# Attention scores of two batches from bf16 stacks in an eight-core transformer block

### What is the reference?

```python
xn = layernorm(x)                                   # x: (32, 256, 128) f32
h = layernorm(xn) * ln1_g + ln1_b
q, k, v = split(h @ in_proj_w.T + in_proj_b)        # 16 heads of 8
scores = einsum('bhqd,bhkd->bhqk', q, k) / sqrt(8) + mask   # causal, relative positions
o = softmax(scores) @ v
y = xn + o @ out_w.T + out_b
s = y + relu(layernorm2(y) @ w1.T + b1) @ w2.T + b2
g = silu(sigmoid(xr @ W_r.T) * (square(relu(xk @ W_k.T)) @ W_v.T))   # xr, xk: shifted mixes of xn
out = x + s * g
```

### What was edited?

For the third and fourth batch, queries and keys are split into three bf16 parts (high, middle, low), by ScalarE and GpSimd. The parts go to DRAM, and from there into stacks of 48 rows for each head: the products of high, middle and low parts that matter are the rows of one contraction. The other 80 rows of the stacks are filled with zeros by DMA behind the constants. The scores of groups 8 to 15 are then bf16 products over 128 rows, one head after the other, and their masked keys go away. Some operations move to other steps, an addition of the second layer norm moves from VectorE to GpSimd, the third unit of turned scores of the last two groups takes a score bank, and the products behind the last step are put in another order.

```diff
+        parts = sb("parts", [128, 2, PARTS, 2, SEQ], BF16)
+        qst = sb("qst", [128, 2, HEADS, SEQ], BF16)
+        kst = sb("kst", [128, 2, HEADS, SEQ], BF16)
+        def unit_bank(g, i):
+            if i == 2 and g >= ALL_GROUPS - 2:
+                return f"psS{g - (ALL_GROUPS - 2)}"
+            return f"psB{i % 2}"
...
+            def fill_rows(n):
+                for stack in (qst, kst):
+                    shape = [TILE - STACK, HEADS * SEQ // 512, 512]
+                    sp.dma_start(stack[STACK:TILE, n].rearrange("p (a h) q -> p a (h q)", h=2),
+                                 idle[STACK:TILE].unsqueeze(1).to_broadcast(shape)).then_inc(s_stack[n], 16)
+            def store_part(n, c, made):
+                sp.wait_ge(made, n + 1)
+                for i in range(2):
+                    sp.dma_start(parts_dram[n, i, c].rearrange("d h q -> h d q"),
+                                 parts[:, n, c, i]).then_inc(s_pout[n][c], 16)
...
+            def load_keys(n, c):
+                sp.wait_ge(s_pout[n][c], 16 * 2)
+                part = parts_dram[n, 1, c:c + 1].rearrange("c d h q -> c d (h q)")
+                sp.dma_start(kst[stack_rows(c), n], part.to_broadcast(
+                    [PARTS - c, HEAD_DIM, HEADS * SEQ])).then_inc(s_stack[n], 16)
...
+            sp.wait_ge(s_idle, 1)
+            fill_rows(0)
+            fill_rows(1)
+            build_stack(0)
+            build_stack(1)
...
+            def remains(n):
+                pool.wait_ge(s_whole, 2 * n + 2)
+                pool.wait_ge(s_hi, n + 1)
+                if n:
+                    pool.wait_ge(s_mid, n)
+                nc.gpsimd.tensor_tensor(rest[:], whole[:, n], parts[:, n, 0], ALU.subtract).then_inc(s_rest, 1)
+            def low(n):
+                pool.wait_ge(s_mid, n + 1)
+                nc.gpsimd.tensor_tensor(parts[:, n, 2], rest[:], parts[:, n, 1], ALU.subtract).then_inc(s_low, 1)
...
             def power2(b):
+                pool.wait_ge(s_mv2, b + 1)
+                nc.gpsimd.tensor_scalar(lnb[:, 0], mv2[:, :, 1], EPS, 0.0, ALU.add, ALU.add).then_inc(s_var2, 1)
...
+                if s == 4:
+                    remains(0)
                 if s == 5:
                     square(0)
                 if s == 6:
-                    keys_apart(2)
+                    differences(1)
                 if s == 7:
-                    differences(1)
+                    remains(1)
                 if s == 8:
+                    low(1)
                     without_down(0)
                 if s == 10:
-                    keys_apart(3)
-                if s == 11:
                     square(1)
...
+            def high(n):
+                act.wait_ge(s_whole, 2 * n + 2)
+                nc.scalar.activation(parts[:, n, 0], whole[:, n], ACT.Copy).then_inc(s_hi, 1)
+            def middle(n):
+                act.wait_ge(s_rest, n + 1)
+                nc.scalar.activation(parts[:, n, 1], rest[:], ACT.Copy).then_inc(s_mid, 1)
...
+            def stacked_scores(g, n, grp):
+                for j in range(GROUP):
+                    ps = claim_scores(g, j)
+                    h = GROUP * j + grp
+                    nc.tensor.matmul(ps[:, 0:TILE], qst[:, n, h, 0:TILE], kst[:, n, h, 0:TILE], start=True, stop=True)
+                    nc.tensor.matmul(ps[:, TILE:SCORES], qst[:, n, h, TILE:SEQ], kst[:, n, h, :], start=True,
+                                     stop=True).then_inc(s_sps, 1)
...
             for i in range(UNITS):
                 turn_scores(g, i)
+            weigh_values(2 * LAST + 1)
             turn_middle(LATE)
-            weigh_values(2 * LAST + 1)
             up(LATE, 0)
+            attend(LAST)
             up(LATE, 1)
-            attend(LAST)
             down_half(LATE, 0)
```

More of the change, by code:

```diff
@@ L47 @@
 UNITS = 3
+STACKED = range(2, BATCHES)
+PARTS = 3
+STACK = PARTS * (PARTS + 1) // 2 * HEAD_DIM
 SQUARE = 32
@@ L145, in gated_block @@
         gate = sb("gate", [128, BATCHES, SEQ])
-        qT = sb("qT", [128, BATCHES, SEQ])
-        kT = sb("kT", [128, BATCHES, SEQ])
-        kM = sb("kM", [128, BATCHES, GROUPS, SEQ])
+        qT = sb("qT", [128, 2, SEQ])
+        kT = sb("kT", [128, 2, SEQ])
+        kM = sb("kM", [128, 2, GROUPS, SEQ])
+        whole = sb("whole", [128, 2, 2, SEQ])
+        rest = sb("rest", [128, 2, SEQ])
+        parts = sb("parts", [128, 2, PARTS, 2, SEQ], BF16)
+        qst = sb("qst", [128, 2, HEADS, SEQ], BF16)
+        kst = sb("kst", [128, 2, HEADS, SEQ], BF16)
+        parts_dram = nc.dram_tensor("parts_dram", (2, 2, PARTS, HEAD_DIM, HEADS, SEQ), BF16).ap()
         score = sb("score", [128, 2, GROUP, SCORES])
@@ L196, in gated_block @@
         s_vps, s_v = sem("s_vps"), sem("s_v")
+        s_whole, s_hi, s_rest, s_mid, s_low = sem("s_whole"), sem("s_hi"), sem("s_rest"), sem("s_mid"), sem("s_low")
+        s_pout = [[sem(f"s_pout{b}_{c}") for c in range(PARTS)] for b in STACKED]
+        s_stack = [sem(f"s_stack{b}") for b in STACKED]
         s_dx, s_xk, s_xr = sem("s_dx"), sem("s_xk"), sem("s_xr")
@@ L242, in gated_block @@
         MIX_K_BANK = ["psP", "psP"]
-        MIX_R_BANK = ["psQ", "psB1"]
+        MIX_R_BANK = ["psB1", "psB1"]
         MIX_Y_BANK = ["psQ", "psB1"]
@@ L280, in store_half, with stack_rows, load_queries, build_stack @@
                 sp.dma_start(ov[b, :, t], yo[:, b % 2, t]).then_inc(s_out[b], 16)
+            def fill_rows(n):
[8 more added lines that the diff above has]
+                                 parts[:, n, c, i]).then_inc(s_pout[n][c], 16)
+            def stack_rows(c):
+                first = (0, 3, 5)[c] * HEAD_DIM
+                return slice(first, first + (PARTS - c) * HEAD_DIM)
+            def load_keys(n, c):
[3 more added lines that the diff above has]
+                    [PARTS - c, HEAD_DIM, HEADS * SEQ])).then_inc(s_stack[n], 16)
+            def load_queries(n, c):
+                sp.wait_ge(s_pout[n][PARTS - 1 - c], 16 * 2)
+                sp.dma_start(qst[stack_rows(c), n], parts_dram[n, 0, 0:PARTS - c].rearrange(
+                    "c d h q -> (c d) (h q)")).then_inc(s_stack[n], 16)
+            def build_stack(n):
+                store_part(n, 0, s_hi)
+                store_part(n, 1, s_mid)
+                load_keys(n, 0)
+                load_queries(n, 2)
+                store_part(n, 2, s_low)
+                load_keys(n, 1)
+                load_queries(n, 1)
+                load_keys(n, 2)
+                load_queries(n, 0)
             load_x(0)
@@ L410, in _ @@
                     norm2(s // GROUPS - 1)
+                if s == 5:
+                    low(0)
                 if s < ALL_GROUPS - 1:
@@ L471, in queries @@
                     act.wait_ge(s_kaps, b + 1)
-                nc.scalar.activation(qT[:, b], q_source(b), ACT.Identity, scale=QSCALE, bias=bqs[:]).then_inc(s_q, 1)
+                dst, done = (whole[:, b - 2, 0], s_whole) if b in STACKED else (qT[:, b], s_q)
+                nc.scalar.activation(dst, q_source(b), ACT.Identity, scale=QSCALE, bias=bqs[:]).then_inc(done, 1)
             def keys(b):
-                nc.scalar.activation(kT[:, b], k_source(b), ACT.Identity, bias=col(C_BK)).then_inc(s_kT, 1)
+                dst, done = (whole[:, b - 2, 1], s_whole) if b in STACKED else (kT[:, b], s_kT)
+                nc.scalar.activation(dst, k_source(b), ACT.Identity, bias=col(C_BK)).then_inc(done, 1)
+            def high(n):
[4 more added lines that the diff above has]
+                nc.scalar.activation(parts[:, n, 1], rest[:], ACT.Copy).then_inc(s_mid, 1)
             def values(p):
@@ L515, in exponentiate @@
                     act.wait_ge(s_pv, g // 2 - 1)
-                nc.scalar.activation(prob[:, g % HELD, i], bank[f"psB{i % 2}"][:], ACT.Exp).then_inc(s_prob, 1)
+                nc.scalar.activation(prob[:, g % HELD, i], bank[unit_bank(g, i)][:], ACT.Exp).then_inc(s_prob, 1)
             def take_middle(b):
@@ L556, in _ @@
                     turned0(3)
-                if s == 5:
-                    tanh_r(0)
-                if s == 6:
                     queries(2)
                     keys(2)
+                    high(0)
+                if s == 5:
+                    middle(0)
+                if s == 6:
+                    tanh_r(0)
+                if s == 7:
+                    queries(3)
+                    keys(3)
+                if s == 8:
+                    middle(1)
                 if s == 8:
@@ L565, in _ @@
                     hidden(0, 1)
-                if s == 10:
-                    queries(3)
-                    keys(3)
                 if s == 12:
@@ L580, in _ @@
                     exponentiate(g, 1)
+                if s == 7:
+                    high(1)
                 if s == 8:
@@ L753, in middle_stats @@
                 ins.then_inc(s_mv2, 1)
-                dve.wait_ge(s_mv2, b + 1)
-                nc.vector.tensor_scalar(lnb[:, 0], mv2[:, :, 1], EPS, None, ALU.add).then_inc(s_var2, 1)
```

(28 more changed lines are left out.)

### Where does the old version spend its time?

One profiled execution on the slowest core, in us unless ns is written; L12 is line 12 of the kernel. 1 busy time (PEld: TensorE's weight loads), 2 busy tenths in 40 slices (PEclk: granted clock), 3 DMA queues, 4 the chain that ended last, 5 costly groups with the idle time before them and its releaser, 6 DMA issues.

```text
span 100.5 us, 2787 instructions; the slowest of 8 cores (99.2 to 100.5 us)
## 1 busy us (share of the span) xinstructions
PE 90.4 (90%) x933; PEld 67.3 (67%) x933; DVE 76.9 (76%) x383; ACT 65.8 (65%) x149; POOL 66.9 (67%) x93
## 2 busy tenths in 40 slices
PE   5977897979999997998999999999999996999790
PEld 2334584756777776866765896889688654687680
DVE  4475959898896849998999799995886698066261
ACT  5023874999886938568997694579572996650520
POOL 7749867799341936997797098939770968922820
PEclk9999999999999999999999999999999999999999
DMA  2988995000000000000000000000020010000011
GB/s 59 145 157 279 303 355 207 22 0 0 0 10 0 0 0 10 0 0 0 3 7 0 0 0 10 0 0 0 3 55 0 0 55 0 7 3 0 0 52 52
DMA packets 3214, 4.51 MB, mean 45 GB/s; under 512 B 256, under 2 KB 2432, under 8 KB 3200
## 3 DMA queue, kind: packets, MB, share of 16 engines
q1 hardware_dynamic: 3200, 4.34, 15.7%
HBM read 3.81 MB, written 0.52 MB: 43 GB/s over the span
## 4 chain that ended last, share of the span: by engine, by line
PE 65%; DMA 10%; ACT 8%; DVE 7%; issue 4%; SPq 3%; DVEq 0%; ACTq 0%
PE psB L880 19%; DMA relA<-in_rel_qk 10%; PE psQ L1010 10%; PE psP L1049 6%; PE psS L968 5%; PE psS L971 5%; DVE score L694 5%; ACT prob L516 3%; ACT score L508 2%; PE psS L1040 2%; SPq L268 2%; PE psP L1040 2%; PE psQ L1040 2%; PE psP L931 2%; PE psS L1064 2%
## 5 line engine op out<-in xcount | busy, mean ns | idle before, releaser
L694 DVE CUSTOM_DVE_ANT_0 score<-psS,relA 128x128 f32<-128x128 f32 (+1 forms) x128 | 36.8, 352 | 7.1 <-PE psS L971 6.1
L344 POOL TENSOR_TENSOR score<-negmax,score 128x256 f32<-128x256 f32 (+2 forms) x34 | 26.1, 789 | 19.6 <-DVE negmax L694 19.6
L516 ACT ACTIVATE prob<-psB 128x512 f32<-128x512 f32 x48 | 27.4, 598 | 11.2 <-PE psB L880 11.0
L880 PE MATMUL psB<-cst,score 128*128 128x128 f32 x192 | 28.0, 280 | 2.2 <-ACT prob L516 1.9
L880 PEld LDWEIGHTS psB<-cst,score 128*128 128x128 f32 x192 | 20.7, 141 | 10.5 <-issue 6.0
L508 ACT ACTIVATE score<-score,negmax 128x128 f32<-128x128 f32 (+1 forms) x54 | 21.0, 453 | 3.6 <-DVE negmax L694 3.6
L968 PE MATMUL psS<-kM,qT 32*128 32x128 f32 x128 | 10.8, 321 | 2.0 <-DVE score L706 0.8
L1010 PE MATMUL psQ<-prob,vst 128*32 128x256 f32 (+1 forms) x256 | 12.1, 329 | 0.0
L971 PE MATMUL psS<-kM,qT 32*128 32x256 f32 x128 | 11.2, 384 | 0.0
L968 PEld LDWEIGHTS psS<-kM,qT 32*128 32x128 f32 x128 | 6.9, 183 | 6.1 <-issue 1.8
L694 DVE DVE_READ_ACCUMULATOR2_ANT negmax<- 128x1 f32 x128 | 10.5, 82 | 0.0
(11 more groups left out here) (129 smaller groups left out, 142.8 us busy)
## 6 DMA issues: line engine op xcount, KB each, us to landing
relA<-in_rel_qk SPq DMA_DIRECT2D x4, 512.0 KB, 10.3
cst<-in_consts SPq DMA_DIRECT2D x1, 704.0 KB, 10.4
xin<-in_x SPq DMA_DIRECT2D x4, 128.0 KB, 6.5
out<-yo SPq DMA_DIRECT2D x3, 128.0 KB, 1.9
cst<-in_consts SPq DMA_DIRECT2D x1, 256.0 KB, 9.7
cst<-in_consts SPq DMA_DIRECT2D x1, 200.5 KB, 4.5
out<-yo SPq DMA_DIRECT2D x2, 64.0 KB, 1.6
```

What stands on the lines that cost most here:

```text
L344: ins = nc.gpsimd.tensor_tensor(rows, top, rows, ALU.subtract)
L516: nc.scalar.activation(prob[:, g % HELD, i], bank[f"psB{i % 2}"][:], ACT.Exp).then_inc(s_prob, 1)
L694: ins = nc.vector.tensor_tensor_reduce(out=score[:, g % 2, j, keys], in0=bank[f"psS{j}"][:, keys], in1=relA[:, n % HEADS, SEQ - (t + 1) * ...
L880: return nc.tensor.transpose(dst, src, ident)
```

### How long did it take before?

| what | value |
|---|---|
| time, median of 3 runs | 101.93 us (101.61 to 104.58) |
| profiled execution: time; span of its slowest core | 102.31 us; 100.5 us |
| TensorE busy | 90.4 us (90%) |
| VectorE busy | 76.9 us (77%) |
| GpSimd busy | 66.9 us (67%) |
| ScalarE busy | 65.8 us (65%) |
| f32 scores on TensorE, two lines | 10.8 + 11.2 us busy |
| masked keys on GpSimd | 7.2 us, 4 instructions |

### What did the forecast say?

TensorE was taken as the bound while batches three and four are scored, with VectorE about 4.5 us behind. The sum was 101.9 - 2.2 (scores, maxima) + 0.8 (splits) - 0.5 (end) = 100.0 us, range 97.6 to 102.2.

### Faster or slower?

New time over old: 1.0219, so slower.

The changed kernel takes 104.51 us (median of 5 runs, 104.23 to 107.15) where the kernel before took 102.52 us beside it: a ratio of 1.0219, 95% interval 1.0161 to 1.0278. It is slower by about 2%.

What follows compares the result with a forecast made beforehand.

Steps and rivals of the forecast that it cites:

- the stacks have steps enough to arrive in: Third and fourth batch: the stacks have two to three steps of over 4 us to arrive in.
- The gain on TensorE: Scoring of batches three and four: about 1.5 us from eight groups plus some 0.7 us from earlier maxima, counted as 2.2 us.
- priced a group of bf16 scores at 0.75 us: Scores of batches three and four: 1536 columns a group, estimated at 0.75 us against 0.93 in f32; eight groups give about 1.5 us.
- maxima that start earlier: Each head completes before the next, so VectorE starts its maxima up to 0.4 us earlier, some 0.7 us over all.
- its own line, 2048 columns in 1.03 us: Four bf16 warm products in the profile before stream 2048 columns in 1.03 us, the basis for pricing a group.
- charged 0.8 us: Cost of four 512-element splits on ScalarE and four on GpSimd, less two masked key copies: 0.8 us.
- the place of the cost: ScalarE's new work sits ahead of the exponentials at 18 to 50 us, where TensorE has little idle time; within the 0.8 us.
- The wait for a stack: Scores of the third and fourth batch: the stacks should not be waited for.
- The end: Behind the last step: score banks remove a 0.69 us wait, but down products and last turns start hardly earlier; gain about 0.5 us.
- The route named for a bad outcome: Splits wait for each other and hold up exponentials, last stack store and load arrive late, each costing 1 to 2 us; 103 us.

### Why was the prediction wrong?

The forecast was 100.0 us, a gain of about 2%; measured was a loss of 2.2%, 104.51 us against 102.52 us.

**The main cause is a term that the sum did not have: the four zero fills, four transfers of 640 KB by DMA.** With the fills taken out and the score products kept at 128 rows (reading zeros in place of the stacks), the kernel took 102.61 us, a ratio of 0.9999 (0.9951 to 1.0046) to the kernel before. With them it is 1.0219 (1.0161 to 1.0278). So within half a per cent the fills make all of the loss. The forecast said only that the stacks have steps enough to arrive in; it looked at what waits for the fills and not at what else they share the DMA engines with. The last block of constants, issued ahead of the fills, landed at 19.9 to 21.4 us on the eight cores instead of 17.9 to 18.9. TensorE stood 0.68 to 2.13 us in front of the small bias product of step 2, the first to read the block, where it had not waited before. On the two cores that waited longest the granted clock then fell to 0.50 (1.2 GHz), and on one of them 1.51 us of work took 2.52 us. The time is that of the slowest core: 102.4 us span with such a clock, 100.0 us for the best core. Some 0.5 us of the loss shows on cores at full clock (100.0 to 100.9 us, 99.2 to 100.5 before), the rest on those whose clock fell.

The kernel before with nothing but the fills added took 105.27 us, a ratio of 1.0192 that its interval (0.9874 to 1.051) leaves open; its trace shows the same wait, up to 3.65 us, the same lower clock, and 101.2 to 101.8 us on the cores at full clock. A fall of the clock at 20 to 30 us, behind this wait, shows on one to three cores in each of the four traces with the fills issued at once behind the constants, and in none of the six others (no fills, or fills that waited for the constants to land). Cores of the kernel before fall in some runs too, so not every fall is the fills' doing.

The Trainium skill, in "DMA: Bandwidth & Descriptors", section "Queues, rings and completion order", says that each DMA engine takes descriptors in ring order and that completion signals of different transfers need not come in that order. By that order alone, fills issued behind a block would not be expected to delay it. The traces here show a delay all the same: the block was issued first, and it landed 1.8 to 2.7 us later, core by core, with fills behind it. How they delay it stays open.

**Holding the fills back behind the constants does not pay for them.** Issued once the constants had landed, they removed the wait for the bias product, but TensorE then waited 0.93 to 3.90 us for the first stack, four cores fell to half clock after that, and the time was 105.43 us, a ratio of 1.0251 (0.9972 to 1.053). Other places for the fills, or another way to make the zeros, were not tried.

**The gain on TensorE came out right in sum, in part by luck, and was then lost.** The forecast priced a group of bf16 scores at 0.75 us instead of 0.93 and added 0.7 us for maxima that start earlier, 2.2 us over eight groups. (From its own line, 2048 columns in 1.03 us, the price would be 0.77 us.) TensorE weighs values eight times, once for every two groups. From the fifth to the seventh weighing four groups gained 1.07 us, which is 2.1 us for eight. The split is another: from the product in front of the scores to the one behind them, three of the four groups take 0.30 us less each (1.86 to 1.56 us for the first), and the fourth nothing (2.14 us before, 2.15 after), since TensorE waits 0.86 us for exponentials there. A gain from earlier maxima is not seen by itself.

Between the first and the fifth weighing the kernel without fills and with 128 rows lost 0.98 us with four bf16 groups in the stretch: some 2.05 us of new waits, where the forecast charged 0.8 us. Shown there on one core are 1.11 us of TensorE waiting for exponentials, 0.55 us for the first stack, and 0.51 us more between the first and the second weighing (9.29 us instead of 8.78). The last comes with the moved products: four projection products now stand ahead of a group's scores, the eight gate products behind these scores went to a later step, and TensorE waits 0.41 us for VectorE to free a score bank.

The forecast took ScalarE for the place of the cost. By the trace the costliest piece, the wait for exponentials, starts at VectorE and GpSimd: VectorE's gate and mix ahead of the maxima took 2.78 us beside two GpSimd operations, 1.89 us before. That this is the cause of the wait was not tried. The Trainium skill, in "SBUF — State Buffer", section "SBUF: two separate sides", says that the two share one pair of ports, which a VectorE instruction with two inputs from SBUF and a GpSimd instruction take in turn, each for its whole length. The trace agrees in the main: a mix of 0.75 us in the kernel before took 1.67 us beside a subtraction of 1.15 us that had begun 0.03 us earlier, where a full turn each would give 1.87 us, an estimate from these lengths.

**The wait for a stack was denied and is there.** It was 0.48 to 1.17 us on three of the eight cores of the changed kernel. With the fills taken out and the products over 48 rows, the last store of the first split was issued at 35.3 us on one core and landed 6.8 us later, though such stores take 2.5 us as a median, and the last load took 4.4 us more.

**The end has the wrong sign.** The forecast saw 0.5 us of gain there. The score banks did remove the 0.69 us wait, but with the middle turn behind the last values and attention between the two halves of the up projection the stretch from the seventh weighing to the last up projections grew from 12.57 to 12.84 us; with the order put back it was 12.38 us. In the new order TensorE waits 0.75 us for ScalarE behind the middle turn and 0.49 us in front of the down products; with the order put back it has one wait of 0.65 us for GpSimd instead, in front of the middle turn.

The route named for a bad outcome, 103 us through late parts and splits that wait for each other, describes part of what ate the gain; it is not what made the loss.

### What carries over to other kernels?

A transfer that nobody waits for can still cost, in whatever else is on the DMA engines when it runs: list the transfers in flight and their first consumers before adding megabytes, also behind them in the queue. Where an idle TensorE may lose its clock, price a new wait by what happens behind it too, and on the slowest core. A saving on the bounding engine is worth what the next engine lets through: move work of VectorE and GpSimd with an eye on which of their instructions will then run side by side.

### What did the runs show that was not expected?

- A product over 48 rows keeps the pitch of 0.167 us for each head but loses 0.10 us on each side of a group of eight products: 19.20 us instead of 18.44 us from the fifth to the seventh weighing, four groups. Over all, the kernel without fills took 103.80 us with 48 rows and 102.61 us with 128, ratios of 1.0144 and 0.9999 to the kernel before, so leaving out zero rows was no saving here.
- No single length of idle time tells whether the clock falls. In the changed kernel waits of 1.87 and 2.13 us were followed by half clock and those of up to 1.65 us were not; with the old order at the end put back, one of 1.64 us was, and one of 2.28 us was not. Cores also fell at 10 to 18 us, ahead of these waits, in kernels with and without fills.
